# One load queue, warm-ups from one fill, and scans over differences for the last pair of a gated recurrence

**Profile.** One profiled execution on the slowest core, in us unless ns is written; L12 is line 12 of the kernel. 1 busy time (PEld: TensorE's weight loads), 2 busy tenths in 40 slices (PEclk: granted clock), 3 DMA queues, 4 the chain that ended last, 5 costly groups with the idle time before them and its releaser, 6 DMA issues.

```text
span 145.1 us, 1915 instructions; the slowest of 8 cores (143.4 to 145.1 us)
## 1 busy us (share of the span) xinstructions
PE 136.1 (94%) x588; PEld 110.1 (76%) x588; DVE 118.4 (82%) x105; ACT 85.2 (59%) x96; POOL 25.4 (17%) x40
## 2 busy tenths in 40 slices
PE   3999999999999999999999999999999999999910
PEld 1388888888888888888888888888888888888800
DVE  2526855699899698899899879879999999987990
ACT  3326659999999999978879679678423110000000
POOL 7000040006015024030040020020031222222000
PEclk9999999999999999999999999999999999999995
DMA  3999919955997998999466345354039679999731
GB/s 88 245 211 308 294 39 382 334 147 57 193 218 162 201 209 197 174 232 187 63 171 123 148 56 105 131 60 88 7 38 193 85 123 132 112 135 109 172 146 73
DMA packets 6922, 22.29 MB, mean 154 GB/s; under 512 B 1024, under 2 KB 1280, under 8 KB 6144
## 3 DMA queue, kind: packets, MB, share of 16 engines
q0 software_dynamic: 3024, 13.69, 53.4%
q1 hardware_dynamic: 3744, 8.35, 17.8%
q10 hardware_dynamic: 144, 0.13, 0.3%
HBM read 14.77 MB, written 7.40 MB: 153 GB/s over the span
## 4 chain that ended last, share of the span: by engine, by line
PE 92%; DVE 2%; issue 2%; DVEq 1%
PE logits L758 26%; PE logits L757 26%; PE logits L756 26%; PE logits L717 10%; PE logits L710 4%; DVE retain L589 1%; DVE retain L573 1%; DVEq L56 0%; DVE retain L616 0%; DVE ripple L631 0%; DVE ripple L633 0%; DVE retain L598 0%; DVEq L613 0%; DVEq L614 0%; DVEq L550 0%
## 5 line engine op out<-in xcount | busy, mean ns | idle before, releaser
L756 PE MATMUL logits<-x_high,wg_high 128*128 128x512 f32 x108 | 42.0, 389 | 0.0
L757 PE MATMUL logits<-x_low,wg_high 128*128 128x512 f32 x108 | 42.0, 389 | 0.0
L758 PE MATMUL logits<-x_high,wg_low 128*128 128x512 f32 x108 | 42.0, 389 | 0.0
L756 PE MATMUL logits<-x_high,wc_high 128*128 128x512 f32 x64 | 24.9, 389 | 0.0
L757 PE MATMUL logits<-x_low,wc_high 128*128 128x512 f32 x64 | 24.9, 389 | 0.0
L758 PE MATMUL logits<-x_high,wc_low 128*128 128x512 f32 x64 | 24.9, 389 | 0.0
L757 PEld LDWEIGHTS logits<-x_low,wg_high 128*128 128x128 f32 x108 | 20.3, 188 | 4.2
L756 PEld LDWEIGHTS logits<-x_high,wg_high 128*128 128x128 f32 x108 | 20.3, 188 | 4.2
L758 PEld LDWEIGHTS logits<-x_high,wg_low 128*128 128x128 f32 x108 | 20.3, 188 | 4.1
L527 DVE TENSOR_TENSOR_SCAN state<-retain,start_at 128x1032 f32<-128x1032 f32 x8 | 18.5, 2308 | 2.9 <-ACT retain L389 2.9
L537 DVE TENSOR_TENSOR_SCAN total<-retain,ones_at 128x516 f32<-128x516 f32 x16 | 19.4, 1215 | 0.0
(11 more groups left out here) (57 smaller groups left out, 164.0 us busy)
## 6 DMA issues: line engine op xcount, KB each, us to landing
state<-x_rows_dram POOLq DMA_DIRECT2D x8, 516.0 KB, 6.7
out_dram<-state SPq DMA_DIRECT2D x6, 516.0 KB, 5.0
x_high<-x_dram POOLq DMA_DIRECT2D x2, 1024.0 KB, 6.6
x_low<-x_dram POOLq DMA_DIRECT2D x2, 1024.0 KB, 9.9
weight<-w_gates_dram SPq DMA_DIRECT2D x7, 256.0 KB, 7.8
out_dram<-state POOLq DMA_DIRECT2D x3, 516.0 KB, 7.0
x_tile<-x_rows_dram SPq DMA_DIRECT2D x4, 258.0 KB, 7.6
state<-x_rows_dram SPq DMA_DIRECT2D x2, 516.0 KB, 7.8
```

Of the source, the lines that this page charges most:

```text
L756: nc.tensor.matmul(bank[:, :], high, xh, start=c == 0, stop=False)
L757: nc.tensor.matmul(bank[:, :], high, xl, start=False, stop=False)
L758: done = nc.tensor.matmul(bank[:, :], low, xh, start=False, stop=c == KC - 1)
```

**Old kernel.**

| what | value |
|---|---|
| time, median of 3 runs | 146.28 us (145.99 to 165.04) |
| the profiled execution, its own time | 146.68 us |
| its span on the slowest core | 145.1 us |
| TensorE busy | 136.1 us, 94% of the span |
| VectorE busy | 118.4 us, 82% |
| ScalarE busy | 85.2 us, 59% |
| chain that ended last, share of TensorE | 92% |
| in that chain, 60 of the first products | 13.88 us |
| four scans of unit 15 | 1.61 us |

**Task.**

```python
f = sigmoid(x @ W_f.T + b_f)
i = sigmoid(x @ W_i.T + b_i)
s = f + i + 1e-8
f, i = f / s, i / s
info = i * (x @ W_h.T + b_h)
L = cumsum(log(f + 1e-8), axis=1)          # over the 128 steps of time
scaling = exp(L[:, -1:] - pad_left(L)[:, :-1])
hidden = cumsum(scaling * info, axis=1) + exp(L) * cond[:, None, :]
out = x + hidden
```

**Patch.** All first loads go through SyncE's queue: the first half of W's first chunk is issued there behind x's first chunk, where ScalarE's queue had issued it. The data of the warm-ups is filled by one memset in float32, whose two halves are the two bfloat16 values that two fills wrote before. Two warm-ups run on a constant of the framework, without a wait for the fill, six on the filled data, and two, as before, behind x's arrival: ten where there were twelve. At the end both units of the last pair, 14 and 15, are summed by four scans each over the differences of the base, so that the difference is taken for both at once; unit 14's addition is gone, and the additions of units 12 and 13 stand right behind their own scans.

```diff
-WARM_UPS = 10
+FIRST_WARM_UPS = 2
+WARM_UPS = 6
 CAST_WARM_UPS = 2
+RIPPLE = float(np.array([0xBF333FA6], np.uint32).view(np.float32)[0])
...
-        ripple = sb("ripple", [P, TOK], BF16)
+        ripple = sb("ripple", [P, TOK // 2])
...
                 if c == 0:
+                    sp.dma_start(raw[0][:, FIRST_W], w_source(0)[:, FIRST_W]).then_inc(first_w_loaded, 16)
                     sp.dma_start(raw[0][:, REST_W], w_source(0)[:, REST_W]).then_inc(w_loaded[0], 16)
...
-                if u < UNITS - 1:
+                if u < 2 * last:
                     sp.wait_ge(whole_ready, n + 1)
                 else:
-                    sp.wait_ge(last_ready, GB)
+                    sp.wait_ge(last_ready, (u - 2 * last + 1) * GB)
...
-            act.dma_start(raw[0][:, FIRST_W], w_source(0)[:, FIRST_W]).then_inc(first_w_loaded, 16)
...
-            change = steps(x_tile[:, 0, 0:TOK])
-            last_base = state[:, last % 2, 1, :]
+            change = x_tile[:, 0:2, 0:TOK].rearrange("p j (b s) -> p j b s", s=TIME)
+            last_base = state[:, last % 2, :, :]
...
-                step_before = last_base.rearrange("p (b s) -> p b s", s=PAD)[:, :, 0:TIME]
-                nc.vector.tensor_tensor(change, behind_pads(last_base), step_before, ALU.subtract).then_inc(last_steps, 1)
+                batches = last_base.rearrange("p j (b s) -> p j b s", s=PAD)
+                nc.vector.tensor_tensor(
+                    change, batches[:, :, :, 1:PAD], batches[:, :, :, 0:TIME], ALU.subtract
+                ).then_inc(last_steps, 1)
...
-            nc.vector.memset(ripple[:, :], 1.3).then_inc(ripple_ready, 1)
-            dve.wait_ge(ripple_ready, 1)
-            nc.vector.memset(ripple[:, ::2], -0.7).then_inc(ripple_ready, 1)
+            nc.vector.memset(ripple[:, :], RIPPLE).then_inc(ripple_ready, 1)
...
-            for u in range(2 * BY_UNIT, UNITS - 1):
+            for u in range(2 * BY_UNIT, 2 * last):
                 gate_candidate(u)
-                if u > 2 * WHOLE:
-
-                    finish_whole(u - 1)
                 sum_unit(u)
+                if u >= 2 * WHOLE:
+                    finish_whole(u)
                 if u == 2 * BY_UNIT:
 
                     change_last()
-            finish_whole(UNITS - 2)
-            gate_candidate(UNITS - 1)
-            for b in range(GB):
-                sum_last(b)
+            for j in range(2):
+                gate_candidate(2 * last + j)
+                for b in range(GB):
+                    sum_last(j, b)
...
-            pe.wait_ge(ripple_ready, 2)
-            warm_up(WARM_UPS)
+            ones = nc.const_aps.tensor(1.0, [P, TOK], BF16)
+            columns = ripple[:, :].bitcast(BF16)
+            warm_up(ones, FIRST_WARM_UPS)
+            pe.wait_ge(ripple_ready, 1)
+            warm_up(columns, WARM_UPS)
             pe.wait_ge(first_x_loaded[0], 16)
-            warm_up(CAST_WARM_UPS)
+            warm_up(columns, CAST_WARM_UPS)
             first_gates()
```

More of the change, by code:

```diff
@@ L607, in change_last, with sum_last @@
                 dve.wait_ge(cand_gated, gated(2 * MOVED - 1))
-                step_before = last_base.rearrange("p (b s) -> p b s", s=PAD)[:, :, 0:TIME]
-                nc.vector.tensor_tensor(change, behind_pads(last_base), step_before, ALU.subtract).then_inc(last_steps, 1)
-            def sum_last(b):
-                dve.wait_ge(cand_gated, gated(UNITS - 1))
+                batches = last_base.rearrange("p j (b s) -> p j b s", s=PAD)
+                nc.vector.tensor_tensor(
+                    change, batches[:, :, :, 1:PAD], batches[:, :, :, 0:TIME], ALU.subtract
+                ).then_inc(last_steps, 1)
+            def sum_last(j, b):
+                dve.wait_ge(cand_gated, gated(2 * last + j))
                 dve.wait_ge(last_steps, 1)
-                t = info_of(last)[:, 1, b * PAD + 1 : (b + 1) * PAD]
+                t = info_of(last)[:, j, b * PAD + 1 : (b + 1) * PAD]
                 nc.vector.tensor_tensor_scan(
-                    t, change[:, b, :], t, last_base[:, b * PAD : b * PAD + 1], ALU.add, ALU.add
+                    t, change[:, j, b, :], t, last_base[:, j, b * PAD : b * PAD + 1], ALU.add, ALU.add
                 ).then_inc(last_ready, 1)
@@ L706, in weights_of, with warm_up @@
                 return wg_high[:, q, c, cols], wg_low[:, q, c, cols]
-            def warm_up(count):
+            def warm_up(data, count):
                 for _ in range(count):
-                    nc.tensor.matmul(
-                        logit_bank[BANKS - 1][:, :], ripple[:, 0:P], ripple[:, :], start=True, stop=True
-                    )
+                    nc.tensor.matmul(logit_bank[BANKS - 1][:, :], data[:, 0:P], data, start=True, stop=True)
             def first_part(tiles, c, low_w, low_x):
```

**Outcome.** New time over old: 0.9911, so faster.

The changed kernel takes 145.2 us in the median against 146.13 us before, 8 runs each. Two runs on each side were disturbed; between the undisturbed ones the ratio is 0.9911, with a 95% interval of 0.9885 to 0.9937, which is about 1.3 us of 146.1. The profiled execution took 144.52 us with a span of 142.9 us; the one of before took 146.68 with 145.1. So the two traces lie 2.2 us apart where the times lie 1.3 apart. On the slowest core the 2.2 us are made up of a last product that ends 1.17 us earlier, a gap from there to the last gate that is 0.54 us shorter, and 0.46 us less from the last scan to the span's end (3.34 before, 2.88 after); that last part differs as much between the cores of one execution.

What follows compares the result with a forecast made beforehand. The prediction took TensorE to bound the kernel, with only VectorE's tail and the last store behind the last product: 146.28 - 0.85 (start) - 0.4 (end) = 145.0 us, range 144.2 to 146.2.

Steps and rivals of the forecast that it cites:

- The sum: Whole kernel: 146.28 us less 0.85 at the start and 0.4 at the end gives 145.0 us.
- the term of the start: Head: true products begin near 6.2 us instead of 7.08, a gain of 0.85 us.
- What holds the first product: Head: the last two warm-ups wait for x at about 5.25 us, end near 6.1; W's half cast by about 6.2.
- A start that comes earlier by some time moves the whole run by that time: Whole run: TensorE never lacks work beyond a fraction of a microsecond, so an earlier start shifts everything equally.
- The term of 0.4 us: Tail: without unit 14's addition and with unit 13's moved ahead, the last gate comes at 138.8 us, not 139.22.
- The doubled difference: Near the end, unit 11's time: the longer difference falls mostly into VectorE's idle time.
- The strongest way to the other side: Head: TensorE idles 4.8 to 5.25 us, its pace rises anew, ten products at 0.44 cost 2.0 us more: 146.6 us.

**Why the prediction was right or wrong.**

The main cause of the gain is that TensorE begins its true products about a microsecond earlier (at 6.03 us on the slowest core, 7.08 before) and gets there without a long pause; the order of the loads, x ahead of W, is what keeps the pause short: with W's half put back on ScalarE's queue, the changed kernel took 146.82 us, a ratio of 1.0028. With the start alone changed, loads and warm-ups, the kernel took 145.32 us, a ratio of 0.9959 to the kernel before. Neither part of it gains by itself: with W's first half moved behind x in the queue and nothing else changed the ratio was 0.9999, with the new warm-ups alone 1.0053. That the pause makes the new warm-ups slow is shown by four more of them in it, with the loads as before: 0.9938. The rearranged end gives a ratio of 0.9976 by itself.

- **The sum.** 145.0 us was forecast, 0.85 from the start and 0.4 from the end; the measured ratio is 0.9911 (0.9885 to 0.9937), about 1.3 us of gain, and the median was 145.2. Timed alone, the start gave 0.6 us (0.2 to 1.0) and the end 0.35 us (0.1 to 0.6), so that neither term can be told from its forecast. But the step that led to the term of the start, when x lands, was wrong, and that the term came out is in part luck.
- **What holds the first product.** The forecast took x to arrive as before, at 5.25 us, and W's half to come 0.4 us later, so that two last warm-ups would end near 6.1 and products begin near 6.2. They began at 6.03 on the slowest core, but by another route: x was cast at 3.94 us in place of 5.29, all warm-ups were over by 5.52, and TensorE then waited 0.51 us for W's half. It was luck that this load held the products to nearly the time that the forecast had from the warm-ups; on the two cores where W's half was cast by 4.6 us they began at 5.12 and 5.13. Over the eight cores x was cast from 3.90 to 5.02 us, and from 4.82 to 6.32 before; W's half from 4.57 to 5.59, and from 5.00 to 6.50 before. The forecast treated the queue move as a delay of W; it was an earlier x, and W's half came no later either. The Trainium skill, in "DMA: Bandwidth & Descriptors", section "Issuing engines are not separate DMA queues", says that transfers issued from several engines run on the same 16 DMA engines and interleave. These traces agree: with W's half issued at the same moment as x from ScalarE's queue, x was cast at 5.83 us before in the median of the eight cores, with W's half behind it in one queue at 4.33. In the five kernels measured with two queues this median lies between 5.27 and 5.83 us, in the three with one queue between 4.33 and 4.49.
- **"A start that comes earlier by some time moves the whole run by that time."** This step held only in part. On the slowest core of the changed kernel it held: products 1.05 us earlier at the start, 1.17 at the end. With the start alone changed, the slowest core began at 6.12 us and then waited 0.55 us at 12.38 for a following chunk of W, and its last product came only 0.71 us earlier than that of the slowest core before. The forecast had not set the arrival of the following chunks against the earlier need.
- **The end.** The last gate was forecast 0.3 us behind the last product's end and came 0.20 behind it; before it was 0.74. The term of 0.4 us was 0.54 in the traces and 0.35 us, with 0.1 to 0.6 as its interval, when the end alone was timed. The doubled difference, 1.20 us in place of 0.67, did fall into idle time: before the change VectorE idled 0.44 us ahead of unit 12's gate, and with it that gate starts at 129.34 us, 0.19 us behind the end of its last product, as it did before (0.18), so no delay reaches the last gate.
- **The strongest way to the other side.** It was that a pause between the warm-ups and x costs TensorE its pace, for 146.6 us. In the changed kernel no core lost it, where the longest single pause in the trace was 0.77 us. With W's half put back on ScalarE's queue it happened: a core that paused 1.44 us had a granted clock of 0.50, which is 1.2 in place of 2.4 GHz, from about 7.3 to 10.7 us, and the kernel took 146.82 us. With the warm-ups alone changed it cost as much, 146.79 us, and four more warm-ups in the pause brought that kernel to 145.63 us. The forecast had the rise of the clock begin anew behind a pause of 0.45 us; no core lost the pace behind one of 0.77 us or less, and on three cores with 1.44 to 1.63 us it had risen and fell again. The price was near: 2.0 us forecast, and 1.6 us on the core that paused 1.44 us, from its first product to the end of its last (132.64 us, on the other seven 130.9 to 131.1). The 146.6 us doesn't follow from it, as 145.0 + 2.0 is 147.0. What decides, when x lands, the forecast had wrong, on the lucky side. The Trainium skill, in "TensorE: Matmul & The Clock Gate", section "Part 1: The HAM clock gate (the "warmup" mystery)", says that the array runs at 1.2 GHz by default and after idling, and at 2.4 GHz once it has been kept busy; the fall to 0.50 behind the pauses agrees.

Two things stay open. The times of the changed kernel stand in two groups, 144.38 to 144.85 and 145.55 to 145.66 us, and in the upper group one or two cores have spans of 143.9 to 144.1 us at a mean granted clock of 0.994 to 0.998. A fall to 0.50 for over 3 us of 144 would bring the mean to 0.99 or less, so such a fall didn't hold them; whether a pace that had not yet risen or a wait for a chunk of W did isn't shown, as the profiled execution was of the lower group. Also, filled warm-ups together with the load queue and the new end were not tried.

**What to carry to other kernels.**

Let warm-ups last until the first operands land on the slowest core. Here shortening them was a gain only where the data came earlier too, and four more warm-ups of at most 0.43 us each turned a kernel at 1.0053 of the time before into one at 0.9938. When a start is moved ahead, set each following load against the new time of its use, or a part of the gain is given back there, as with the wait of 0.55 us here. And put the operand that gates everything alone at the head of the queue: here a load issued beside it from ScalarE's queue went with an x that was cast about 1 us later.

**What the hardware showed that was not expected.**

- The granted clock did not fall in the pause but when work had begun again: on the core that paused from 4.67 to 6.30 us, warm-ups and products ran at the quick pace until about 8 us, then at a granted clock of 0.50 until about 11.4, with TensorE busy from 6.30 us on.
- The granted clock of the records is 1.00 in the first microseconds of every run, although the warm-ups there take 0.43 us each, nearly twice the 0.23 from start to start of later products with as many columns. At the start the pace has to be read from the durations.
- The time from the last scan to the end of the span, the last store, varied from 2.5 to 3.3 us between the cores of one execution of the kernel before, with the same store on each. It goes with what the neighbouring core does. In the traces of the two kernels and the six experiments the last scans of seven pairs of cores (0 and 1, 2 and 3, and so on) end within 0.2 us of each other, counted from each core's own start, and all fourteen cores then took 2.97 to 3.37 us; of the 44 cores whose pair lies 0.44 us or more apart, 43 took 2.35 to 2.87 us; the three pairs between took from 2.52 to 3.05. That the two stores hold each other up fits this, but no run tested it.
